# Layer norms as the last part of the stage in front of them, weights one stage ahead

## What was changed

The stage of the norm is gone. Each stage that writes x now also makes hT for the layer behind it, by pairs of token tiles: VectorE adds a pair and takes its statistics and its variance, GpSimd raises that to the power -0.5 and makes a shift, ScalarE writes the normed rows, TensorE transposes them into a PSUM bank that is free by then, and ScalarE or VectorE copies it. The second norms are folded into the scale by a formula (for the root mean square, the variance v gives 1/sqrt((1 + 1e-6) v + 1e-11)); x plus the normed x is made by GpSimd inside the next stage. A stage begins by fetching, or fetches when its own transfers are issued, the weights of the layer behind it, the first two weight tiles of feed forwards and wide attentions among them. The feed forwards open their sums with the first matmul instead of with four matmuls of zeros, and close them with the last one; L2f's scale of the down weights is multiplied into the weight tile by GpSimd. The output is stored by pairs. The core of the diff:

```diff
+class Next:
...
+    def load(self, sp):
+        for to, source in self.columns:
+            sp.dma_start(to[:], source).then_inc(self.columns_in, 16)
+        for to, source in self.loads:
+            sp.dma_start(to[:], source).then_inc(self.coming, 16)
+
+    def finish(self, sp):
+        if self.kind == "store":
+            for n, q in enumerate(self.pairs):
+                two = slice(2 * q, 2 * q + 2)
+                sp.wait_ge(self.x_added, n + 1)
+                sp.dma_start(self.outs.rearrange("(t p) d -> p t d", p=P)[:, two, :], self.core.x[:, two, :]
+                             ).then_inc(self.stored, 16)
+            sp.wait_ge(self.stored, 16 * len(self.pairs))
+        if self.loads:
+            sp.wait_ge(self.coming, 16 * len(self.loads))
+
+    def add(self, dve, q, src):
+
+        two = self.core.x[:, 2 * q:2 * q + 2, :]
+        return dve.tensor_tensor(two, two, src, ALU.add).then_inc(self.x_added, 1)
+
+    def find_spread(self, dve, q, loaded=None):
+
...
+        a, b = 2 * q, 2 * q + 1
+        if loaded is None:
+            dve.wait_ge(self.x_added, self.pairs.index(q) + 1)
+        else:
+            dve.wait_ge(loaded, 16)
+        n = 4 * self.pairs.index(q)
+        dve.bn_stats(core.stats[:, a, :], core.x[:, a, :]).then_inc(done, 1)
+        dve.bn_stats(core.stats[:, b, :], core.x[:, b, :]).then_inc(done, 1)
+        dve.wait_ge(done, n + 1)
+        dve.bn_aggr(core.mv[:, a, :], core.stats[:, a, :]).then_inc(done, 1)
+        dve.wait_ge(done, n + 2)
+        dve.bn_aggr(core.mv[:, b, :], core.stats[:, b, :]).then_inc(done, 1)
+        dve.wait_ge(done, n + 4)
+        by, more = (1.0 + 1e-6, 1e-5 * 1e-6) if self.kind == "rms" else (1.0, 1e-5)
+        dve.tensor_scalar(core.scale[:, a:b + 1], core.mv[:, a:b + 1, 1], by, more, ALU.mult, ALU.add
+                          ).then_inc(self.spread, 1)
+
+    def find_scale(self, pool, q):
+
...
+        inverse_root, root, inverse = core.powers[:, 0:2], core.powers[:, 8:10], core.powers[:, 16:18]
+        n = (5 if self.kind == "norm" else 2) * self.pairs.index(q)
+        pool.wait_ge(self.spread, self.pairs.index(q) + 1)
+        if self.kind == "norm":
+
+            pool.tensor_tensor(scale, scale, root, ALU.pow).then_inc(done, 1)
+            pool.tensor_tensor(shift, variance, root, ALU.pow).then_inc(done, 1)
...
+        else:
+            pool.tensor_scalar(shift, mean, -1.0, None, ALU.mult).then_inc(done, 1)
+            pool.tensor_tensor(scale, scale, inverse_root, ALU.pow).then_inc(done, 1)
+            pool.wait_ge(done, n + 2)
+            pool.tensor_tensor(shift, shift, scale, ALU.mult).then_inc(self.shifted, 1)
+            return
+        pool.tensor_tensor(shift, mean, scale, ALU.mult).then_inc(self.turned_mean, 1)
+        pool.wait_ge(self.turned_mean, self.pairs.index(q) + 1)
+        pool.tensor_scalar(shift, shift, -1.0, None, ALU.mult).then_inc(self.shifted, 1)
+
+    def row(self, act, q):
+
...
+        act.wait_ge(self.shifted, self.pairs.index(q) + 1)
+        for t in (2 * q, 2 * q + 1):
+            last = act.activation(core.h[:, t, :], core.x[:, t, :], ACT.Identity, bias=core.shift[:, t:t + 1],
+                                  scale=core.scale[:, t:t + 1])
+        last.then_inc(self.rows_act, 1)
+
+    def turn(self, pe, q, bank):
+
...
+        pe.wait_ge(self.rows_act, self.pairs.index(q) + 1)
+        for c in range(DC):
+            for e in range(2):
+                last = pe.transpose(bank[:, (2 * c + e) * P:(2 * c + e + 1) * P],
+                                    core.h[:, 2 * q + e, c * P:(c + 1) * P], core.ident[:])
+        last.then_inc(self.rows_turned, 1)
+
+    def kept(self, engine, q):
+
+        engine.wait_ge(self.written, self.pairs.index(q) + 1)
+
...
+    def keep(self, engine, copy, scaled, by_act, q, bank):
+
+        if self.kind == "store":
+            return
+        part = slice(2 * q * P, (2 * q + 2) * P)
+        if self.kind is None:
+            if by_act == (q in self.kept_by_act):
+                engine.wait_ge(self.rows_turned, self.pairs.index(q) + 1)
+                copy(self.core.hT[:, :, part], bank[:].rearrange("p (c t) -> p c t", c=DC)).then_inc(self.written, 1)
+            return
+        for n, (to, columns) in enumerate(self.outs):
+            if by_act != (n == 1):
+                continue
+            engine.wait_ge(self.rows_turned, self.pairs.index(q) + 1)
+            engine.wait_ge(self.columns_in, 16 * len(self.columns))
+            if n:
+                engine.wait_ge(self.written, DC * (self.pairs.index(q) + 1))
+            for c in range(DC):
+                scaled(to[:, c, part], bank[:, c * 2 * P:(c + 1) * 2 * P], *[w[:, c:c + 1] for w in columns]
+                       ).then_inc(self.also_written if n else self.written, 1)
...
+            for q in range(4):
+                two = slice(2 * q, 2 * q + 2)
+                sp.dma_start(x[:, two, :], core.dram["x"].rearrange("(t p) d -> p t d", p=P)[:, two, :]
+                             ).then_inc(loaded[q], 16)
+            following.load(sp)
             sp.wait_ge(rows_set, 1)
             sp.dma_start(core.ones_rows.rearrange("i (h t) -> (i h) t", t=TOK), rows[:]).then_inc(rows_stored, 16)
-            sp.wait_ge(loaded, 32)
             sp.wait_ge(rows_stored, 16)
+            following.finish(sp)
 
         @block.vector
         def _(dve):
...
+            for q in range(4):
+                following.find_spread(dve, q, loaded[q])
+            for q in range(4):
+                following.keep_dve(dve, q, bank[q])
+
+        @block.scalar
+        def _(act):
+            for q in range(4):
+                act.wait_ge(loaded[q], 16)
+                following.row(act, q)
+                if q in (1, 3):
+                    following.keep_act(act, q, bank[q])
+
+        @block.tensor
+        def _(pe):
+            pe.wait_ge(ones_set, 3)
+            for q in range(4):
+                following.turn(pe, q, bank[q])
...
+                q = pair_before(n)
+                if q is not None:
+                    if q >= 2:
+                        following.kept(pe, q - 2)
+                    following.turn(nc.tensor, q, ps_next[q % 2])
+            following.kept(pe, 1)
+            following.turn(nc.tensor, 3, ps_next[1])
...
+                if n % (2 * per) == 5 and n > 2 * per:
+                    following.row(act, n // (2 * per) - 1)
+                if n % (2 * per) == 7 and n > 2 * per:
+                    following.keep_act(act, n // (2 * per) - 1, ps_next[(n // (2 * per) - 1) % 2])
+            following.row(act, 3)
+            following.keep_act(act, 3, ps_next[1])
...
+            def add(q):
+                dve.wait_ge(ready, 2 * per * (q + 1))
+                following.add(nc.vector, q, ps_y[q % 2][:].rearrange("p (t d) -> p t d", t=2))
+                following.find_spread(nc.vector, q)
+
             for n in range(0, NL, 2):
                 copy_lot(dve, nc.vector.tensor_copy, n)
-                t = n // per - 1
-                if n % per == per - 2 and t >= 0:
-                    dve.wait_ge(ready, (t + 1) * per)
-                    nc.vector.tensor_tensor(x[:, t, :], x[:, t, :], ps_y[t % 2][:, 0:D], ALU.add).then_inc(added, 1)
-            dve.wait_ge(ready, NL)
-            nc.vector.tensor_tensor(x[:, NT - 1, :], x[:, NT - 1, :], ps_y[(NT - 1) % 2][:, 0:D], ALU.add)
+                if n % (2 * per) == 2 and n > 2 * per:
+                    add(n // (2 * per) - 1)
+            add(3)
...
             for k in range(0, TURNS):
                 for b in range(body):
                     sp.wait_ge(lowered, k * UNITS + (2 * b + 2))
-                    sp.dma_start(w[b % 2][:], core.dram[f"{name}_w"][bass.ds(k * body + b, 1)].rearrange(
-                        "a p n -> (a p) n")).then_inc(w_in[b % 2], 16)
+                    if k or b >= 2:
+                        sp.dma_start(w[b % 2][:], core.dram[f"{name}_w"][k * body + b]).then_inc(w_in[b % 2], 16)
...
+            if down_by is not None:
+                for k in range(0, TURNS):
+                    for b in range(body):
+                        wait_weights(pool, k, b)
+                        part = w[b % 2][:, 2 * D:3 * D]
+                        nc.gpsimd.tensor_tensor(part, part, down_by[:], ALU.mult).then_inc(down_scaled, 1)
...
-            pe.wait_ge(zeroed, 1)
-            for n in range(4):
-                nc.tensor.matmul(ps_out[n][:], zeros[:, 0:P], zeros[:], start=True, stop=False)
...
-                                            start=False, stop=False, skip_group_check=True)
+                                            start=opens and t % 2 == 0, stop=closes, skip_group_check=True)
...
-            for n in range(4):
-                last = nc.tensor.matmul(ps_out[n][:], zeros[:, 0:P], zeros[:], start=False, stop=True)
-            last.then_inc(finished, 1)
+            for q in range(4):
+                following.turn(nc.tensor, q, free_bank(q))
...
```

(139 more changed lines are left out.)

601 lines of the change are left out of this document (308 added, 293 removed).

## The computation

```python
x = L0_attn_a_x
x = x + _L0_attn_a_ref(_layernorm(x, axis=-1), ...)
x = x + _L0_ffn_ref(_layernorm(x, axis=-1), L0_ffn_ln1_w, L0_ffn_ln2_w, ...)
x = x + _L0_attn_b_ref(_layernorm(x, axis=-1), L0_attn_b_norm_scale, ...)
...
x = x + _L3_ffn_ref(_layernorm(x, axis=-1), ...)
```

## The kernel as it stood

| | before |
|---|---|
| median of 3 runs | 3447.56 us (3442.39 to 3450.13) |
| the profiled execution | 3441.8 us |
| its span | 3440.1 us |
| granted TensorE clock, mean | 0.943 |
| PE / DVE / ACT / POOL busy | 88% / 42% / 31% / 13% |
| TensorE's waits before the transposes of norms | 88.1 us (12 waits), 39.2 us (3), 7.6 us (1) |
| its waits for the zeros at a feed forward's start | 8.3 us (L1f), 5.3 us (L0g), 3.9 us (L2f), 2 waits each |
| its waits for first weights | 6.9 us (L2f), 4.2 (L2b), 4.1 (L2a), 2.6 (L0g), 2.0 (L1f), 0.7 (gate) |

### Its profile

One profiled execution on the slowest core, in us unless ns is written; L12 is line 12 of the kernel. 1 busy time (PEld: TensorE's weight loads), 2 busy tenths in 40 slices (PEclk: granted clock), 3 DMA queues, 4 the chain that ended last, 5 costly groups with the idle time before them and its releaser, 6 DMA issues. The chain is left out here.

```text
span 3440.1 us, 41681 instructions
## 1 busy us (share of the span) xinstructions
PE 3033.3 (88%) x15632; PEld 1881.0 (55%) x15646; DVE 1447.7 (42%) x3459; ACT 1072.5 (31%) x1888; POOL 452.8 (13%) x454
## 2 busy tenths in 40 slices
PE   7979988799976998699899999987999999879745
PEld 3444445534534555355477777764777778544513
DVE  6767226674134112411243334323333332267597
ACT  3636314445011111111144444311343332126332
POOL 1020000110000221022100000001333330020053
PEclk9999989999967999699999999998999999989989
DMA  3011010110100331123100000000000000021131
GB/s 83 20 51 38 23 32 1 32 58 12 32 12 25 93 89 57 45 86 86 57 10 15 15 15 34 1 20 24 15 15 13 12 35 1 30 59 34 27 138 61
DMA packets 70436, 129.37 MB, mean 38 GB/s; under 512 B 15838, under 2 KB 43840, under 8 KB 69968
## 3 DMA queue, kind: packets, MB, share of 16 engines
q1 hardware_dynamic: 68316, 125.12, 11.9%
q10 hardware_dynamic: 1920, 1.57, 0.2%
HBM read 99.55 MB, written 1.54 MB: 29 GB/s over the span
## 5 line engine op out<-in xcount | busy, mean ns | idle before, releaser
L1900 DVE TENSOR_TENSOR L1f_inner<-L1f_ps_up,L1f_gate 128x512 f32<-128x512 f32 x96 | 66.4, 692 | 453.5 <-POOL L1f_gate L1829 453.5
L1368 ACT ACTIVATE L2b_tanh<-L2b_ps_scores,L2b_inverse 128x512 f32<-128x512 f32 x192 | 110.6, 580 | 284.4 <-PE L2b_ps_scores L1325 284.4
L1884 ACT ACTIVATE L1f_gate<-L1f_ps_gate 128x512 f32<-128x512 f32 x96 | 57.3, 597 | 450.8 <-PE L1f_ps_up L1852 450.8
L1861 PE MATMUL L1f_ps_out<-L1f_w,L1f_inner 128*128 128x256 f32 x768 | 182.3, 381 | 8.2 <-DVE L1f_inner L1900 8.2
L1846 PE MATMUL L1f_ps_gate<-hT,L1f_w 128*128 128x512 f32 x384 | 184.3, 603 | 2.0 <-DMA L1f_w<-in_L1f_w 2.0
L976 ACT ACTIVATE L0f_weights<-L0f_ps_scores 128x1024 f32<-128x1024 f32 (+1 forms) x192 | 149.6, 812 | 108.2 <-PE L0f_ps_scores L821 81.0
L1852 PE MATMUL L1f_ps_up<-hT,L1f_w 128*128 128x512 f32 x384 | 182.9, 599 | 0.0
L1861 PEld LDWEIGHTS L1f_ps_out<-L1f_w,L1f_inner 128*128 128x128 f32 x768 | 145.5, 190 | 68.1 <-issue 40.1
L1688 ACT ACTIVATE L2a_probs<-L2a_ps_scores,L2a_negmax 128x128 f32<-128x128 f32 (+7 forms) x128 | 94.8, 740 | 252.4 <-DVE L2a_negmax L1726 252.4
L1829 POOL TENSOR_TENSOR L1f_gate<-L1f_gate,L1f_weight 128x512 f32<-128x512 f32 x96 | 121.5, 1265 | 391.1 <-ACT L1f_gate L1884 391.1
L296 PE MATMUL norm_ps_turned<-ident,norm_h 128*128 128x128 f32 x240 | 58.5, 429 | 127.3 <-DVE norm_h L225 88.1
(11 more groups left out here) (506 smaller groups left out, 5902.3 us busy)
## 6 DMA issues: line engine op xcount, KB each, us to landing
L1f_w<-in_L1f_w SPq DMA_DIRECT2D x48, 384.0 KB, 3.4
L1f_weight<-combine SPq DMA_DIRECT2D x32, 384.0 KB, 4.4
L1f_weight<-combine SPq DMA_DIRECT2D x32, 256.0 KB, 4.5
scan_spread_b<-bc SPq DMA_DIRECT2D x16, 512.0 KB, 4.4
scan_spread_c<-bc SPq DMA_DIRECT2D x16, 512.0 KB, 3.8
L0g_w<-in_L0g_w SPq DMA_DIRECT2D x16, 448.0 KB, 3.2
L0f_qs<-L0f_part SPq DMA_DIRECT2D x96, 64.0 KB, 2.6
L2a_w<-in_L2a_w SPq DMA_DIRECT2D x16, 384.0 KB, 3.0
```

What stands on the lines that cost most here:

```text
L1368: nc.scalar.activation(tanhs[u % 3][:, at:], ps_scores[u % 3][:, at:], ACT.Tanh, scale=inverse[e][:, NT + kt:NT + kt + 1]).then_inc(capped, 1)
L1861: last = nc.tensor.matmul(ps_out[t // 2][:, t % 2 * D:(t % 2 + 1) * D], inner[u % 2][:, i * P:(i + 1) * P], w[b % 2][:, 2 * D:3 * D], star ...
```

## Forecast, written ahead of the run

TensorE's standstill between stages, each ending in a barrier, was taken to be on the path. Norms 62, weights and zeros 22, zero matmuls 8 sum to about 92 us, less 8 for VectorE bursts: 3447.6 - 84 = 3364 us, 3335 to 3395.

## Measured

The kernel now needs 2.3% less time.

The changed kernel took 3366.16 us (median of 4 runs, 3365.12 to 3372.27) against 3446.88 us for the kernel before (4 runs): a ratio of 0.977, 95% interval 0.9758 to 0.9781, or 80.7 us less. Run once more on another occasion it took 3369.32 us (3366.14 to 3371.37). The profiled execution has a span of 3364.3 us at a mean granted TensorE clock of 0.950; before it was 3440.1 us at 0.943.

A forecast was written before the change was run, and what follows sets the result against it.

The forecast's parts named there:

- merged norms: At the norm boundaries: one barrier less, transposes and copies under the statistics; norms together about 62 us, before 8 taken off.
- 8 taken off for the projections: In the projections: VectorE bursts hold up copies; 8 us taken off the sum of about 92.
- weights and zeros: Stage starts: weights one stage ahead and kept zeros leave 22 us; zero matmuls at both ends of six stages about 8.
- the two mechanisms: Stage boundaries: norm work overlapped with one barrier less, about 62 us; waits for weights and zeros removed, 22 and 8 us.
- The double norm ahead of L0 attention b: Third double norm: as much extra as the 9 us less at each root-mean-square norm; 27 us for the three.
- The price of a power: GpSimd behind the last pair: 16 columns take 2.9 us, so two some 0.4; with two small operations 1.1 us.
- The two root-mean-square norms: From the last add's end to the matmul they take 17.7 us; estimated 9 less each.
- Where all adds come late: Scan, low, gate, decay, counted as five boundaries: VectorE strings pairs at about 2 us, chain 12.8 us, nothing gained.
- Behind the feed forwards: After six feed forwards: some 3 us each, 6 where the down scale leaves the adds; 25 us in all.
- Projections and narrow attention: After three projections and attentions, early adds: tail about 7 us instead of 11; 2 to 3 us gained each.
- The start: Start of the kernel: gives 4 us, counted within the norms' 62.

## Afterwards

### Why the prediction was right, and where its steps were not

The forecast was 3364 us (3335 to 3395) and the measured time 3366.16 us. That they lie 2 us apart is partly luck. The merged norms were forecast to give 54 us, after 8 taken off for the projections, and gave 41; weights and zeros were forecast at 30 and gave 36. The direction was right and so were the two mechanisms, except at the double norm below, and the errors of size offset each other in part.

**The main cause.** The gain of 81 us (77 in the session in which both parts were measured) has two parts. With the norms merged into the stage in front but weights and zeros left as before, the kernel took 3405.3 us against 3446.2 for the kernel before: 41 us. Weights one stage ahead and no zero matmuls gave the other 36 us, 3405.3 to 3369.3 for the changed kernel in the same session. From the other side, with the norms put back into a stage of their own and all else kept, it took 3411.0 us, 45 us more than the changed kernel's 3366.2; up to some 16 of these, by its boundaries of 19.8 and 20.1 us where its plain ones took 12, belong to the order of copies in that version.

**Norms, forecast at 62 us with the start.** A gap is the time from the last matmul of one stage's own work to the first of the next. The sixteen gaps that hold a norm fell from 224.3 to 166.4 us, and to 172.9 in the run with the merging alone, which is 51 us without the effect of the weights. The step was mis-sized by about 11. Less the 8 us that the forecast took off for the projections, it expected 54, and the timed merging gave 41. The rest of the miss is a term that the forecast put at nothing outside the projections: inside its stages the kernel with the merging alone spent 3210.7 us, where the kernel before spent 3192.3, 18.4 more. Of these the two projections have 2.6 and the two L0g 7.1.

**The double norm ahead of L0 attention b, forecast 12 us, got 2.4.** This step failed. It was priced as if the closed form made it as cheap as the others. But the closed form is seven GpSimd operations a pair, three of them powers, and GpSimd became the pace: 3.3 us a pair, a boundary of 17.3 us where 19.7 stood. With the plain formula in that one place (the second normalisation left out) the boundary was 9.8 us. The price of a power was wrong too: I scaled 2.9 us for 16 columns down to 0.4 for two, and it was 0.73. (In a plain pair this did no harm: its three GpSimd operations took 1.2 us where 1.1 was forecast, as the two small ones were priced too high.) The three sizes in the traces, 0.73 us for 2 columns, 1.67 for 8 and 2.90 for 16, lie on a line of about 0.42 us plus 0.155 us a column; the fixed part had been left out.

**The two root-mean-square norms, forecast 9 us each, gave 7.7 and 8.9.** Near the forecast. A pass of squares over eight tiles, a second root and a second scaling are gone at each.

**Where all adds come late, forecast nothing, gave 0.8 to 3.6 us.** The reasoning held in its main point: pairs are strung on VectorE, 1.8 us apart where 2 were estimated, and the end of scan takes 11.8 us from the first add to the next stage where it took 12.6. Gate gained 3.6 us because it was put in the wrong class: in the changed kernel its first add starts at 1029.91, 5.1 us ahead of the end of its last matmul. I had also counted five such boundaries; there are four, as the last stage has no norm behind it.

**Behind the feed forwards, forecast 3 us each and 6 for L2f.** Plain ones gave 1.2 (L0g to keys) and 1.1 (L1f to decay), L1f to L2a about 0.9 with its weights left late; behind L2f 4.7 (to L2b, with its weights left late) and 4.7. The sign was right and the size too large: four strings of VectorE still stand behind the last matmuls.

**Projections and narrow attention, forecast 2 to 3 us each after costs, gave 4.5, 4.5 and 3.0 in the gaps.** The transposes that moved into the projections cost 1.3 us in each, 71.0 us where they took 69.7. The 8 us taken off for bursts on VectorE did not come: this was 2.6.

**Weights and zeros, forecast 22 + 8 = 30 us, measured 36.** The waits of the table were read rightly, but the whole was mis-sized, and the split could not be read from them, because the zeros and the landing of the weights had been hiding each other. With late weights and no zeros, TensorE waited 11.5 us for L0g's first tiles in two stages and 13.4 us for L1f's; with the zeros in front these fell to 4.0 and 2.8. Whoever had removed only the zeros would have seen almost nothing: late weights with zeros took 3405.3 us, without them 3402.9.

**The start, forecast 4 us, gave 1.1.** ScalarE's first activation had to wait for GpSimd's first pair and loaded its table then, 1.28 us from 6.24 on. Not in the forecast at all: the store by pairs took 2.6 us off the end.

**The clock, not in the forecast either.** The granted clock is recorded as either full (2.4 GHz) or half (1.2 GHz) here: 392 us at half in the kernel before (mean 0.943) and 339 in the changed one (0.950). The windows of the changed kernel around the double norm show how it falls (window, length, busy us and count of PE, PEld, DVE, ACT, POOL, then clock, DMA share, GB/s):

```profile
470.00:490.00 20.00, 15.14 (x48) 8.32 (x46) 8.12 (x26) 2.29 (x4) 4.76 (x11) 0.98 0.00 0
490.00:500.00 10.00, 3.45 (x14) 2.14 (x12) 2.98 (x6) 3.27 (x6) 6.90 (x17) 0.50 0.00 0
500.00:510.00 10.00, 8.58 (x16) 3.67 (x16) 0.99 (x2) 1.02 (x1) 7.83 (x9) 0.69 0.57 198
510.00:530.00 20.00, 16.97 (x91) 11.10 (x89) 4.07 (x4) 3.84 (x5) 4.21 (x4) 1.00 0.00 1
```

In the boundary (484.35 to 501.64) TensorE is busy 3.45 of 10 us and its clock is 0.50; the next stage's first matmuls still run partly at half, at 0.69, and then it is 1.00. The Trainium skill, TensorE: Matmul & The Clock Gate, Part 1, says that the default state is throttled to 1.2 GHz and that activity releases it to 2.4 GHz; the trace agrees with that in these windows. In a gap TensorE mostly waits; inside a stage, time at half clock costs up to half its length. By the clock's records, from the kernel before to the changed one the time at half clock fell from 155.5 to 108.1 us in the gaps, but only from 236.7 to 231.0 inside the stages. So of the 81 us at most about 3 (an estimate, half of 5.7) come from a faster clock inside the stages: here the shorter boundaries gave back little more than themselves.

The clock does account for much of what two of the other kernels spent inside their stages. With late weights and no zeros they had 267.7 us at half clock inside their stages, 36.7 more than the changed kernel, and the merging alone had 268.8, 32.1 more than the kernel before. At half of that, up to 18 and 16 us (estimates), it is enough for the 13.3 and most of the 18.4 us more inside the stages. Part of it lies in stages that no edit touches: L3a had 24.7 us at half clock with late weights against 13.4 in the changed kernel. The run of the changed kernel without any edit had 238.5 us. Why these two kernels had so much more stays open.

Left open as well: how much of the gain at the two root-mean-square boundaries, and so of the 41 us, is the closed form and how much the overlap. The version with the norms apart had its own 4.0 us a pair there.

### What to carry to other kernels

Where short stages are separated by barriers, price a boundary as the chain of the last piece behind the last matmul, and ask which engine paces the pieces: merging helps most where adds come early (11.2 to 6.7 us), and little where all of them come at the end (12.6 to 11.8). Replacing a pass over data by a formula on a few numbers moves work to the engine that evaluates it; count its operations times their fixed cost, for each piece. Two waits at a stage's start, here for zeros and for weights, can hide each other, so take them away together or expect neither to show its size alone. And a transfer issued at a stage's own start is waited for on top of the barrier, not in place of it.

### What the runs showed of the hardware that was not expected

GpSimd's power took 0.73 us for 2 columns, 1.67 for 8 and 2.90 for 16, on 128 partitions, while its products and sums of 2 columns took 0.20 to 0.23 us. A stage's first weight tile, issued at its start, made TensorE wait 4.2 to 6.8 us, and this was not a slow transfer: in seven of eight stages the first matmul came 3.1 to 3.6 us behind the issue, in line with the median of 3.0 to 3.5 us from issue to landing (in the eighth 4.3), and the rest of the wait had passed before the issue. And the same kernel's TensorE stages differ from run to run: the second L0g took 104.3 us and 107.4 us in two runs of the same code.
